# Maxima, ranks, codes and lists at other places of a fused graph network's turn

## What was changed

The tables of places are altered: maxima 0 to 4 stand at other tiles, the codes and lists of tiles 2, 3, 5 and 7 in front of or inside the set-up of a layer, and other pieces one tile earlier. Ranks of the pair (2, 3) go to the start of a turn, with mask 3, and write the accumulation banks ps_acc instead of ps_s. The first half of the aggregate's matmuls (sage_agg half 0) moves from the end of a turn to the start of the next. The features of half 0 are transposed before the second half of the aggregate. beside on VectorE does marks and lists first, then folds, picks and the maximum; list_sets of tiles 4 to 7 waits also for the gather that last read its index buffer. The prologue's maxima are reordered to fit.

```diff
     AGG_TURN = (2, 10)
-    AGG_JOIN = (2, 13)
+    AGG_JOIN = (2, 12)
...
-    TURNS = {(1, -1): 3, (1, 1): 4, (1, 2): 5, (1, 7): 6, (2, 0): 7, (3, 1): 8, (3, 2): 9, (3, 7): 10}
+    TURNS = {(1, 0): 4, (1, 1): 5, (1, 6): 6, (2, 0): 7, (3, 0): 8, (3, 1): 9, (3, 7): 10}
     RANKS = {
-        (1, 3): (4, (0, 1)), (1, 4): (4, (2, 3)), (2, 8): (6, (0, 1)), (2, 9): (6, (2, 3)),
-        (3, 4): (8, (0, 1)), (3, 5): (8, (2, 3)),
+        (1, 2): (4, (0, 1)), (1, 3): (4, (2, 3)), (2, 7): (6, (0, 1)), (2, 8): (6, (2, 3)),
+        (3, 3): (8, (0, 1)), (3, 4): (8, (2, 3)),
     }
-    NEAR = {(1, 5): (4, 5), (2, 10): (6, 7), (3, 6): (8, 9)}
-    CODES = {(1, 0): 2, (1, 1): 3, (1, 6): 4, (2, -1): 5, (2, 12): 6, (2, 15): 7, (3, 7): 8}
-    LISTS = {(1, 0): 2, (1, 2): 3, (1, 6): 4, (2, -1): 5, (2, 12): 6, (2, 15): 7, (3, 7): 8}
-    MAXIMA = {(1, 0): 0, (1, 7): 1, (2, 0): 2, (2, 7): 3, (3, 0): 4, (3, 1): 5, (3, 7): 6}
-    ONE_HOTS = {(1, 4): 0, (1, 6): 1, (2, 11): 2, (2, 13): 3}
+    NEAR = {(1, 4): (4, 5), (2, 9): (6, 7), (3, 5): (8, 9)}
+    CODES = {(1, 5): 4, (2, 10): 6, (3, 6): 8}
+    LISTS = {(1, 0): 3, (1, 6): 4, (2, -1): 5, (2, 11): 6, (3, -1): 7, (3, 6): 8}
+    MAXIMA = {(1, 2): 0, (2, 0): 1, (2, 3): 2, (2, 7): 3, (2, 14): 4, (3, 1): 5, (3, 7): 6}
+    ONE_HOTS = {(1, 5): 0, (2, -1): 1, (2, 10): 2, (2, 12): 3}
     UNIT_MAXIMA = {(2, -1): 0, (3, 0): 3}
...
                 step.settle()
+                if t >= T // 2:
+                    old = t - T // 2
+                    of_slot = len(range(old % SLOTS, T, SLOTS))
+                    dve.wait_ge(gather_done[old % SLOTS], b * (16 * FIRST * of_slot) + 16 * FIRST * (old // SLOTS + 1))
                 dve.wait_ge(codes_ps, n + 1)
...
+                for t in NEAR[layer, i] if (layer, i) in NEAR else []:
+                    for at in ahead(b, t, more2):
+                        mark_near(*at)
+                for at in ahead(b, LISTS[layer, i], more2) if (layer, i) in LISTS else []:
+                    if LISTS[layer, i] == T:
+                        next_rows()
+                    list_sets(*at)
                 if (layer, i) in UNIT_MAXIMA:
...
                     pick(b + 1, ONE_HOTS[layer, i])
-                for t in NEAR[layer, i] if (layer, i) in NEAR else []:
-                    for at in ahead(b, t, more2):
-                        mark_near(*at)
                 if (layer, i) in MAXIMA:
                     take_maximum(b + 1, MAXIMA[layer, i])
-                for at in ahead(b, LISTS[layer, i], more2) if (layer, i) in LISTS else []:
-                    if LISTS[layer, i] == T:
-                        next_rows()
-                    list_sets(*at)
...
                     part_last(b + 1)
-                    for t in (2, 3):
-                        mark_near(b + 1, t)
                 if more and layer == 3:
...
                         beside(b, layer, -1, more2)
+                        if layer == 1:
+                            for t in (2, 3):
+                                mark_near(b + 1, t)
+                            list_sets(b + 1, 2)
                     attention(b, layer, more, more2)
...
                 for t in range(2):
-                    if pair > 1:
-                        take_maximum(0, 2 * pair - 4 + t)
                     list_sets(0, 2 * pair + t)
+                if pair > 1:
+                    take_maximum(0, 2 * pair - 3)
                 for b in batches:
                     build_sets(b)
+                if pair < 3:
+                    take_maximum(0, 2 * pair - 2)
             part_remainder(0)
...
                     pick(0, u + 2)
+                if u == 1:
+                    take_maximum(0, 4)
             for pair in range(T // 2):
...
             join(0, 0)
-            take_maximum(0, 4)
             take_maximum(0, 5)
...
-            def keep_rank(b, t, r):
+            def keep_rank(b, t, r, src):
                 pair = b * (T // 2) + t // 2
...
                 nc.scalar.activation(ranks[:, t // 4, 2 * r:2 * r + 2, t % 4 * P:(t % 4 + 2) * P],
-                                     ps_s[:, r % 2, :].rearrange("p (j n) -> p j n", n=2 * P), ACT.Copy)\
+                                     src[:, r % 2, :].rearrange("p (j n) -> p j n", n=2 * P), ACT.Copy)\
                   .then_inc(rank_kept, 1)
...
                     norm(xc, h, 0, range(T // 2))
+                    if more:
+                        for r in range(4):
+                            keep_rank(b + 1, 2, r, ps_acc)
                 keep_turned(b, layer, 0, hT)
-                if more and layer == 1:
-                    for r in (0, 1):
-                        keep_rank(b + 1, 2, r)
                 act.wait_ge(norm_ready, b * 6 + 2 * layer + 2)
...
                       .then_inc(mid_ready, 1)
-                if more and layer == 1:
-                    for r in (2, 3):
-                        keep_rank(b + 1, 2, r)
                 if layer == 2:
...
             def turn(b, more, more2):
+                if more:
+                    keep_and_cast(b, 3, more2)
                 for layer in (1, 2, 3):
...
                                 for r in rounds:
-                                    keep_rank(*at, r)
+                                    keep_rank(*at, r, ps_s)
                         scale_halves(b, layer, i)
...
                 for r in range(4):
-                    keep_rank(b, t, r)
+                    keep_rank(b, t, r, ps_s)
...
-            def rank(b, t, r):
+            def rank(b, t, r, dst):
...
                     for k in range(j + 1):
-                        ins = nc.tensor.matmul(ps_s[:, r % 2, j % 2 * 2 * P:(j % 2 + 1) * 2 * P].rearrange(
+                        ins = nc.tensor.matmul(dst[:, r % 2, j % 2 * 2 * P:(j % 2 + 1) * 2 * P].rearrange(
                             "p (t n) -> p t n", t=2),
...
                         for r in rounds:
-                            rank(*at, r)
+                            rank(*at, r, ps_s)
...
-                for half in range(2):
+                for half in range(int(layer == 1), 2):
                     if more and layer == 3 and not half:
...
                     if more and not half:
-                        if layer == 1:
-
-                            pe.wait_ge(sage_used, 2 * b + 2)
-                            for r in (0, 1):
-                                rank(b + 1, 2, r)
-                        elif layer == 2:
+                        if layer == 2:
+                            make_codes(b + 1, 5)
...
                         else:
+                            make_codes(b + 1, 7)
...
                             unit(b + 1, NP)
+                if more and layer == 1:
+                    make_codes(b + 1, 2)
+
+                    pe.wait_ge(rank_kept, 2 * (b + 1) * T + 8)
                 for t in range(T):
...
                 if more and layer == 1:
-                    for r in (2, 3):
-                        rank(b + 1, 2, r)
+                    pe.wait_ge(exp_in_ready, b * 6 + 2)
+                    make_codes(b + 1, 3)
                 if more and layer == 2:
...
             def turn(b, more, more2):
+                sage_agg(b, 0)
+                if more:
+                    turn_mask(b + 1, 3)
+
+                    pe.wait_ge(sage_used, 2 * b + 1)
+                    for r in range(4):
+                        rank(b + 1, 2, r, ps_acc)
+                turn_features(b, 1, 0, h, b * (3 * T) + B * T)
                 sage_agg(b, 1)
...
                     make_codes(*at)
-                if more:
-                    sage_agg(b + 1, 0)
...
             for r in range(4):
-                rank(0, 0, r)
+                rank(0, 0, r, ps_s)
             pe.wait_ge(diag_ready, 10)
...
                 for r in range(4):
-                    rank(0, t, r)
+                    rank(0, t, r, ps_s)
                 make_codes(0, t)
...
             turn_early(0, 1)
+            turn_agg(0, 0)
             pe.wait_ge(rank_kept, 2 * T)
...
                 unit(0, u)
-            turn_agg(0, 0)
             turn_mask(1, 0)
...
             for r in range(4):
-                rank(1, 0, r)
+                rank(1, 0, r, ps_s)
             turn_mask(1, 2)
...
             make_codes(1, 1)
-            sage_agg(0, 0)
             with pe.Fori(0, B - 2) as b:
```

## The program it belongs to

```python
# layer 0
scores = jnp.where(A != 0, -jnp.arange(N), -inf)
vals, idx = jax.lax.top_k(scores, 25)          # the 25 first neighbours
agg = X[idx] (invalid: -inf), .max(axis=2)     # with 0.0 where degree <= 25
out = relu(concat([X, agg]) @ W + b)
# layers 1 to 3
e = leaky_relu(s1[:, :, None] + s2[:, None, :], 0.2)
attention = softmax(where(adj > 0, e, NEG_BIG), axis=2)
h_prime = attention @ h                        # layer 1: elu of it
# all
x = x + layer(relu(layernorm(x)))
```

## Baseline

| | us |
|---|---|
| median of 3 runs (range) | 2442.59 (2442.29 to 2444.88) |
| profiled execution, own time | 2447.03 |
| its span | 2445.3 |
| TensorE (PE) busy | 1518.8 (62%) |
| VectorE (DVE) busy | 1669.2 (68%) |
| ScalarE (ACT) busy | 1057.8 (43%) |
| GpSimd (POOL) busy | 1501.3 (61%) |
| chain that ended last, by engine | PE 35%, DVE 35%, issue 12%, ACT 12%, DMA 3%, POOL 2% |
| maxima (L552), 64 of them | 330.3 busy, 5172 ns each |
| stretch 0 to 284 | before the first turn |
| stretch 2240 to 2445 | last turn, which prepares nothing |

### One profiled run, no edit

One profiled execution on the slowest core, in us unless ns is written; L12 is line 12 of the kernel. 1 busy time (PEld: TensorE's weight loads), 2 busy tenths in 40 slices (PEclk: granted clock), 3 DMA queues, 4 the chain that ended last, 5 costly groups with the idle time before them and its releaser, 6 DMA issues.

```text
span 2445.3 us, 50653 instructions
## 1 busy us (share of the span) xinstructions
PE 1518.8 (62%) x19639; PEld 1210.1 (49%) x19669; DVE 1669.2 (68%) x3877; ACT 1057.8 (43%) x2129; POOL 1501.3 (61%) x1486
## 2 busy tenths in 40 slices
PE   1313456874667647776568747775668847676675
PEld 1201344753555535654546626654537625555565
DVE  5245667766786767875786766875687767875664
ACT  1221155543364244643454343642455443742463
POOL 3777677747676567757677467747677476743000
PEclk7556668986788758877778758887779867877787
DMA  5665332324322333224332333225232332221000
GB/s 171 188 184 150 72 92 59 57 60 87 75 60 55 72 67 77 56 61 89 73 60 58 69 70 73 56 51 95 68 68 50 70 80 65 51 41 34 1 3 10
DMA packets 104988, 175.95 MB, mean 72 GB/s; under 512 B 27282, under 2 KB 68884, under 8 KB 102676
## 3 DMA queue, kind: packets, MB, share of 16 engines
q0 software_dynamic: 47104, 96.56, 21.6%
q1 hardware_dynamic: 57620, 75.84, 9.4%
HBM read 147.13 MB, written 25.17 MB: 70 GB/s over the span
## 4 chain that ended last, share of the span: by engine, by line
PE 35%; DVE 35%; issue 12%; ACT 12%; DMA 3%; POOL 2%; SPq 1%; DVEq 0%; ACTq 0%; POOLq 0%
PE ps_acc L1372 10%; ACT edges L1008 5%; PE ps_s L1173 5%; DVE agg L552 5%; PE ps_acc L1318 4%; PE ps_acc L1380 4%; DVE edges L656 3%; PE ps_x L1283 3%; DVE top L527 2%; DVE part L734 2%; PE ps_x L1211 2%; DMA adj_in<-in_adj_dram 2%; DVE edges L668 2%; DVE codes L530 2%; PE ps_acc L1385 2%
## 5 line engine op out<-in xcount | busy, mean ns | idle before, releaser
L438 POOL DMA_INDIRECT gathered<-h_table,index x1472 | 1498.8, 1018 | 729.3 <-issue 439.2
L1372 PE MATMUL ps_acc<-part,edges 128*128 128x129 bf16 x6144 | 446.4, 236 | 140.4 <-DVE edges L659 140.4
L1372 PEld LDWEIGHTS ps_acc<-part,edges 128*128 128x128 bf16 x6144 | 405.4, 105 | 175.4 <-DVE edges L659 140.0
L1380 PE MATMUL ps_acc<-part,edges 128*128 128x66 bf16 x6144 | 309.6, 198 | 124.6 <-DVE edges L668 115.5
L1073 ACT ACTIVATE cols<-ps_acc,t_neg 128x33 f32<-128x33 f32 (+1 forms) x384 | 128.9, 345 | 538.2 <-PE ps_acc L1372 378.2
L1380 PEld LDWEIGHTS ps_acc<-part,edges 128*128 128x128 bf16 x6144 | 271.6, 101 | 144.0 <-DVE edges L668 85.8
L552 DVE TENSOR_REDUCE agg<-gathered 128x128 f32<-128x2944 f32 x64 | 330.3, 5172 | 8.2 <-DMA gathered<-h_table,index 8.2
L1385 PE MATMUL ps_acc<-npart,mask 128*128 128x66 bf16 x3072 | 272.6, 200 | 0.0
L1008 ACT ACTIVATE edges<-ps_x,s_steep 128x1024 bf16<-128x1024 f32 x224 | 235.9, 1121 | 60.7 <-PE ps_x L1283 50.3
L966 ACT ACTIVATE near<-ps_mask 128x1024 bf16<-128x1024 bf16 x64 | 65.8, 1028 | 321.8 <-PE ps_mask L1161 316.3
L1173 PE MATMUL ps_s<-near,minus_one 128*128 128x256 bf16 x896 | 152.9, 306 | 51.4 <-ACT ranks L981 51.4
(11 more groups left out here) (149 smaller groups left out, 2430.6 us busy)
## 6 DMA issues: line engine op xcount, KB each, us to landing
adj_in<-in_adj_dram SPq DMA_DIRECT2D x64, 512.0 KB
gathered<-h_table,index POOLq DMA_INDIRECT x1472
h_table<-edges SPq DMA_DIRECT2D x16, 1024.0 KB, 6.4
edges<-in_x_dram SPq DMA_DIRECT2D x8, 512.0 KB, 8.0
h_plain<-edges SPq DMA_DIRECT2D x32, 128.0 KB, 7.8
x_next<-h_plain SPq DMA_DIRECT2D x8, 512.0 KB, 4.3
h<-h_plain SPq DMA_DIRECT2D x8, 512.0 KB, 4.2
x_next<-in_x_dram SPq DMA_DIRECT2D x8, 512.0 KB, 4.4
```

Source lines behind the costliest of these rows:

```text
L438: nc.gpsimd.indirect_dma_start(out=gathered[:, t % SLOTS, k * C:(k + 1) * C], out_offset=None, in_=rows, in_offset=bass.IndirectOffsetOnAx ...
L1372: ins = nc.tensor.matmul(acc[:, side * D1:(side + 1) * D1], edges[:, 2 * side, j, t * P:(t + 1) * P], part[:, k, at:at + D1], start=(j == ...
L1380: nc.tensor.matmul(acc[:, g * 2 * D1:(g + 1) * 2 * D1], edges[:, g0 + g, j, t * P:(t + 1) * P], part[:, k, at:at + 2 * D1], start=(j == g ...
```

## Measured

Run time went down by 4.9%.

| | before | after |
|---|---|---|
| median, us (range) | 2443.74 (2442.29 to 2447.7) | 2323.76 (2320.92 to 2326.72) |
| ratio (95% interval) | | 0.9507 (0.9488 to 0.9525) |
| span of the profiled execution | 2445.3 | 2324.5 |

First the page of after: busy time of each engine; then the chain that ended last; then three of its groups (line, engine, operation, count | busy us, mean ns | idle before, releaser).

The account below looks back on a forecast made before the run. It took the bound to be one repeated 279.3 us turn in which TensorE and VectorE wait for each other. 14 - 3 = 11, cut to 10 us a turn, times 7 turns gave 70 us: 2372 us, between 2345 and 2412.

Parts of the forecast that it names:

- the cut: Whole turn: the sum of 14 - 3 = 11 us was lowered to 10 us a turn for what the prediction might overlook.
- layer 3: Layer 3 of a turn: loses a maximum that nobody waited for; no gain or loss was put in the sum.
- Layer 1, forecast 14 us a turn: Layer 1: about 8 us off TensorE's way as list 2 moves ahead, 6 us as maximum and pick leave the end.
- The seam and the set-up of layer 1, forecast net zero: Turn's start: 1.5 us lost to ranks delaying the aggregate, about 1.5 won where two ranks and marks leave mid layer 1.
- Layer 2, forecast 3 us lost: Layer 2: two maxima more, one list less, 10.2 less 3.5 us of VectorE work, mostly taken by idle time; 3 lost.
- GpSimd is no limit: GpSimd's gathers: 1498.8 us of work and 439.2 us waiting for issue, 242 us per batch, so not what bounds the kernel.
- Strongest way to slower: Maximum at (2,3) delays second head group's edges, seam ranks the aggregate, each 5 to 8 us: about 2455 us; slower 0.05.

## Afterwards

### Why the prediction was too small

The words used here: a turn runs the attention layers 1 to 3 of one graph and prepares layer 0 of the next. The seam is its start, ahead of layer 1, where TensorE stood idle for 17.75 us until VectorE had taken the last maximum over gathered rows. Each graph has eight tiles; maximum, list, codes and mask 2 are those of tile 2, and codes 3 can be made only when list 2 is done. The hole ahead of layer 1 is the 10.54 us in which VectorE waited, in the set-up, for that layer's features; the set-up reaches from the second half's norm to the first edges.

**The main cause of the gain.** About nine tenths of the 120 us came from the seven turns (109 us), and the largest single part there is one move: mask 3 and the ranks of tiles 2 and 3 into the seam, so that marks and list of tile 2 fit the hole ahead of layer 1 and codes 3 its set-up. Done alone on the kernel before, it took 2442.48 to 2354.0 us, 88 us. With that done, TensorE no longer waits in layer 1 for a list that stands behind a maximum (7.75 us a turn before). The new places of the maxima gave nothing on balance: put back in the changed kernel, all of them, they left it at 2316.4 us, no slower than with them (2323.76). That zero hides two large terms. With maximum 4 alone put back the kernel took 2284.4 us; so the new place of maximum 4 costs 39 us, and those of maxima 0 to 2 are worth 32 (2316.4 less 2284.4).

**Which step failed.** The forecast was 10 us a turn, times seven, and nothing outside the turns. Measured were 16.1 us in the turn shown (15.6 on average), and 12.4 us ahead of the turns. Of the 6.1 us that were missed in that turn, layer 2 carries 3.1 (3 lost were forecast, 0.1 was won: 1.4 won in its features, 1.3 lost in the rest), seam and set-up of layer 1 carry 2.1, the cut 1.0 and layer 3 0.9; layer 1 gave 1.0 less than forecast. The term put at nothing was the prologue.

**Layer 1, forecast 14 us a turn: right in kind and nearly in size.** The forecast was 8 us for TensorE's wait on list 2 and 6 us for the maximum and pick in front of the last pair. The trace shows 7.0 and 6.0. Behind them the features of layer 2 took 7.2 us instead of 8.6, which the forecast had not seen; this goes with maximum 1, since the stretch took 7.2 us with the maxima's new places alone and 8.6 with the maxima put back.

**The seam and the set-up of layer 1, forecast net zero: mis-sized.** The forecast took 1.5 us lost for the later aggregate and 1.5 won in the set-up. Measured were 1.4 lost, but 3.5 won up to the first edges of layer 1. The forecast counted only two rounds of ranks and the marks as leaving this stretch; all four rounds and the first half of the features' transposes had left it. In the traces VectorE could start on layer 1's features 8.0 us after the second norm instead of 10.6, with list 2 in that hole, and behind them the marks and the wait for ranks ahead of the marks (0.76 and 0.96 us before) were gone as well. VectorE, the kernel before first:

```profile
1156.48 0.17 DVE L682 TENSOR_REDUCE top_s<-wh 128x1 f32<-128x8 f32 x1 [10.54 <-ACT wh L1029]
...
1168.75 0.76 DVE L513 TENSOR_SCALAR near<-ranks 128x1024 bf16<-128x1024 f16 x2 [0.96 <-ACT ranks L981]
```

```profile
1087.35 0.76 DVE L513 TENSOR_SCALAR near<-ranks 128x1024 bf16<-128x1024 f16 x2
...
1093.18 0.42 DVE L537 TENSOR_SCALAR index<-top,first_row 128x24 uint32<-128x24 f32 x1
1095.32 0.17 DVE L686 TENSOR_REDUCE top_s<-wh 128x1 f32<-128x8 f32 x1 [1.72 <-ACT wh L1038]
```

**Layer 2, forecast 3 us lost: mis-sized.** The forecast let idle time of VectorE take most of two more maxima less one list. VectorE had waited there for ScalarE, 6.2 us for sums and 5.2 us for edges in the turn shown. That idle time took one of the two maxima whole: from the features to the last norm of layer 2 the kernel before took 88.2 us, the changed kernel with all maxima put back 85.4, and with maximum 4 alone put back, so with one maximum more, 85.0. It did not take the other: the changed kernel took 89.5 us. Maximum 4 stands ahead of the last pair and filled what the leaving list 7 had freed; put back to layer 3 alone, it made the kernel 39 us faster. There nobody waits for it (the tiles of layer 3 took 43.9 us with it and 44.0 without), which is what the forecast said of it.

**"Cut to 10 us for what I overlook": the wrong way.** No row carried the cut. On balance what the sum overlooked lay on the gaining side: 16.1 us were measured in the turn shown against 10.

**The prologue, not in the sum at all.** The forecast multiplied by the 7 turns and left out what the diff does before the first. There GpSimd's gathers are the limit, and they stood still 13.4 us in three waits for a slot that a late maximum held. The new order of these maxima alone made the kernel before 11 us faster (2444.99 to 2433.95). The 12.4 us read from the traces are less firm than these 11: in two kernels that left the prologue's maxima in place the gathers stood still 7.4 and 7.8 us instead of 13.4, for a reason that stays open. In the changed kernel the prologue's chain is gathers up to the last one, the transfer, and maximum 7 (start us, us, what):

```profile
277.52 0.94 POOL gathered L438
278.46 0.31 issue
278.77 4.08 DMA gathered<-h_table,index
282.87 5.08 DVE agg L556
```

The prediction's remark that GpSimd is no limit holds inside most turns only: in the changed kernel its gathers make up about 97 us of the chain that ended last between 1860 and 2110 us, in the last turn that prepares a batch. The 4.08 us between the last issue and the maximum are the transfer itself. The Trainium skill, page "Perfetto Trace Analysis", section "DMA Instruction — SWDGE (GPSIMD)", says that the end which the profiler gives such an instruction is that of writing descriptors and not of moving data; the trace agrees, with 4.08 us on top.

**Strongest way to slower: did not come.** It had a maximum delay the edges of the second head group in layer 2, and the ranks in the seam the aggregate, each by 5 to 8 us. The second head group of layer 2 was held up a little: TensorE waited 6.2 us for its edges ahead of the ranks, 3.4 before. The aggregate came 3.0 us later, not 5 to 8.

**The parts do not add up.** Alone, the new order in the prologue gave 11, the move into the seam 88 and the new places of the turn's maxima 47 us, 146 together, and all at once 120. Seam and maxima remove the same wait for list 2, maximum 4 takes back the end of layer 2, and the last two gained some us in the prologue as well (8.5 and 4.9 by their traces). The smaller moves (picks, list 7, the order of marks and maxima at one tile, later pieces one tile earlier) were not tried by themselves; that everything but the turn's maxima gave 129 us (2444.99 to 2316.4), while seam and prologue alone sum to 99, leaves them some 30 us by difference, which is an argument and not a measurement. Put back into layer 1 of the changed kernel, lists 2 and 3 and codes 3 cost 32 us (2323.76 to 2355.63). That suggests about a third of the seam's 88 us for them and the rest for ranks, marks and transposes, which no run parted.

### What to carry to other kernels

In a turn where two engines wait for each other in order, ask of each piece not only how long it is but what stands directly behind it: a 5 us maximum was free behind a tile with no list waiting after it, and cost over 5 us a turn ahead of a layer's last pair. Size the stretch ahead of and behind the loop apart from the loop, with its own limiting engine. When moves are bundled, price each by its own place, since here one of them cost 39 us inside a gain of 120.

### What the chip showed that was not expected

The ranks in the seam run at about half speed. Busy time by stretch in the changed kernel (stretch, length, busy of PE, PEld, DVE, ACT, POOL, then granted clock, DMA share, GB/s), the seam's ranks and a stretch within layer 1:

```profile
1068.00:1080.00 12.00, 8.10 (x39) 5.57 (x40) 8.58 (x22) 3.26 (x8) 8.95 (x11) 0.51 0.20 51
...
1126.00:1132.00 6.00, 6.00 (x81) 5.66 (x79) 5.31 (x6) 2.84 (x7) 4.47 (x6) 1.00 0.42 142
```

The granted clock was 0.51 (about 1.2 GHz, the lower of its two levels) after 5.68 us in which TensorE had done nothing, and 1.00 (2.4 GHz) within layer 1. The 36 matmuls of the four rounds took some 7.6 us in the seam, their wait left out; in layer 1, where four such rounds run at full clock, 3.9. Filling a hole with TensorE work is thus dearer than that work's time elsewhere, though the hole was free.

GpSimd's gathers became slower as the turns became tighter: mean 1018 ns before, 1053 after, 1069 with maximum 4 put back. Those of more than 3 us went from 3 to 16 in the changed kernel. Three stretches of its GpSimd, the first beside the set-up and edges of layer 1 on VectorE, the second beside maximum 0, the third beside two runs of five products of edges and mask in layer 2:

```profile
1104.16 1.85 POOL L438 DMA_INDIRECT gathered<-h_table,index  x1 [0.30 <-issue]
1106.32 1.97 POOL L438 DMA_INDIRECT gathered<-h_table,index  x1 [0.30 <-issue]
...
1129.13 0.95 POOL L438 DMA_INDIRECT gathered<-h_table,index  x1 [0.30 <-issue]
1130.38 0.94 POOL L438 DMA_INDIRECT gathered<-h_table,index  x1 [0.30 <-issue]
...
1211.66 3.89 POOL L438 DMA_INDIRECT gathered<-h_table,index  x1 [0.30 <-issue]
1215.86 3.69 POOL L438 DMA_INDIRECT gathered<-h_table,index  x1 [0.30 <-issue]
```

In these rows a gather's issue takes two to four times as long beside VectorE's wide elementwise work as beside its reduction. The Trainium skill, page "SBUF — State Buffer", section "SBUF: two separate sides", says that VectorE in some modes holds a port pair that GpSimd needs to write descriptors, so that a transfer issued from GpSimd waits. The lengths of 1.85 and 1.97 us against 0.94 agree with it; no run here took the cause apart.
